# A turned tile's copy and the newer tile's reciprocals change places on VectorE in a four-layer cross-attention kernel

## The chip, the cores and the metric

The kernel runs on the 8 cores of one Trainium2 chip. Each core takes 4 of the 32 sequences and works alone; no core waits for another. The metric is the device time of the slowest core in microseconds (us), the median of three runs. The engines of a core are named as in the profile: PE (TensorE), DVE (VectorE), ACT (ScalarE), POOL (GpSimd) and SP (SyncE, which issues the DMAs).

## The reference, cut to what matters

Four layers follow each other on `x` (128 tokens x 512 per sequence), each with a softmax over scores against a context. Layer 0 attends over the columns of the sequence, layer 1 has 32 heads, layer 2 has 16, layer 3 has 16 with 256 keys each, and an MLP ends the work.

```python
A = softmax(einsum('bct,bcs->bts', Mn, Mm)); x = conv(Wo, einsum('bcs,bts->bct', Ml, A)) + x   # layer 0
attn = softmax(q @ k.T * scale + mask); x = layernorm((attn @ v) @ Wo + bo + x)                # layer 1
attn = softmax(q @ k.T * scale + mask); x = x + tanh(gate) * ((attn @ v) @ Wo.T)               # layer 2
attn = softmax(q @ k.T / 32 + mask); r = rmsnorm((attn @ v) @ out_w + out_b + x)               # layer 3
out = gelu(r @ mlp_w1 + b1) @ mlp_w2 + b2 + x
```

Every softmax here is computed as exponentials, their sums, the reciprocals of the sums and a product. The product with `v` needs the probabilities with the keys on the partitions, so each tile of probabilities is turned (transposed) first.

## The kernel before

Work is cut into tiles of 128 x 512 probabilities: 16 of layer 0 (t = -16 to -1) and 80 of the layers 1 to 3 (t = 0 to 79), the latter in six sessions that begin at t = 0, 16, 32, 40, 48 and 64 (two sequences each). A loop over slots `s` issues for each engine, in an order written out by hand, what belongs to that slot. Each engine runs its own list strictly in order and waits on semaphores.

The way of one tile t through the engines:

- PE makes the scores, four tiles at a time, at slot t (line 810), and DVE takes the row maxima out of PSUM (`maxima`, line 1134; `column_maxima`, line 1058, in layer 0).
- ACT takes the exponentials and their sums at slot t (`exponentials`, line 990).
- DVE takes the reciprocals of the sums, 128 x 1 to 128 x 4 numbers, at slot t+1 (`invert`, line 1141). It waits for ACT's exponentials of tile t (`exp_done`).
- POOL multiplies the tile by them at slot t+1 (`normalise`, line 1293). It waits for `recip_done`. Behind each `normalise` POOL's list holds a number of `w_lo` differences (line 165), the low parts of the weights.
- PE turns the tile at slot t+3 (`turn_probs`, line 820; `TURN = 3`) into one of three PSUM banks `t_mm`, which projections use too. It waits for `scaled` (POOL) and for the bank to be free (`mm_kept`).
- ACT (line 974, 52 tiles) or DVE (`keep_turned`, line 1148, 44 tiles) copies the turned tile from PSUM to SBUF at slot t+3, as the table `TURNED_BY_ACT` says. It waits for PE (`mm_done`) and frees the bank.
- PE multiplies with the values (lines 830, 852, 864) some slots later.

So in slot s DVE's list holds, in this order: maxima, `invert(s-1)`, `keep_turned(s-3)` where DVE has that tile, then the rest of the slot: the finish of a layer's output, low parts of split outputs, copies of projections (`keep`) and the rounding of weights (`w_hi`, line 158), for which POOL's `w_lo` waits.

Of the kernel before, what the change touches and what calls it, by code (L numbers as in the profile page):

```python
# [64 lines left out]
def at_least(engine, sem, count):  # L65

    if count > 0:
        engine.wait_ge(sem, count)
# [301 lines left out]
def nth(t):  # L370

    return t + L0_TILES + 1


def together(t):

    return (t + L0_TILES) // TOGETHER + 1
# [109 lines left out]
def layers(core, out):  # L487
# [22 lines left out]
    with ExitStack() as stack:  # L510
# [56 lines left out]
        def tile_at(s, lag):  # L567
            return [s - lag] if -L0_TILES <= s - lag < TILES else []

        def column_tile(t):  # L570

            return divmod(t + L0_TILES, QT)

        def heads(t):
            return HEADS_OF[tile(t)[1]] if t >= 0 else 1
# [8 lines left out]
        def max_slot(t):  # L584

            return t - (1 if t % TOGETHER else 0)
# [9 lines left out]
        def turned_by_act(t):  # L596
            return TURNED_BY_ACT[tile(t)[0] if t >= 0 else -1][t % TOGETHER]
# [6 lines left out]
        def weighed_together(s):  # L604

            return [n * TOGETHER - L0_TILES for n, slot in enumerate(WEIGHED_AT) if slot == s]

        def units_weighed(s):
            return [u for u in range(UNITS) for first in weighed_together(s) if first <= unit_end(u) < first + TOGETHER]

        def columns_weighed(s):
            return [column_tile(first)[0] for first in weighed_together(s) if first < 0]

        def outs_at(s):
            return [u for u in range(UNITS) if out_slot[u] == s]
# [419 lines left out]
        def _(dve):  # L1035
# [19 lines left out]
            def column_maxima(t):  # L1055
                dve.wait_ge(scored, nth(t))
                at_least(dve, exp_done, nth(t - RING))
                dve.tensor_reduce(out=neg_max[:, t % RING, 0:1], in_=sc[t % TOGETHER][:, :], axis=AX.X, op=ALU.max, negate=True).then_inc(max_done, 1)

            def column_finish(b):  # L1060
                dve.wait_ge(weighed, b + 1)
                dve.wait_ge(l0.fold_kept, 2)
                dve.scalar_tensor_tensor(core.x[:, b, :], o_ps[:, :], l0.bol[:, 0:1], core.x[:, b, :], ALU.add, ALU.add).then_inc(o_kept, 1)
# [56 lines left out]
            def maxima(t):  # L1120
                _, layer, group, b, _ = tile(t)
                H = HEADS_OF[layer]
                mask = (core.mask1, core.mask2, core.mask3)[layer - 1][:, group * G + b, :]
                if t == 0:
                    dve.wait_ge(l0.masks_loaded, 3 * 16)
                    jobs.wait_made(dve, mm_done, [("Mn", -1, B - 1)])
                if t == FIRST[2]:
                    dve.wait_ge(l0.masks_made, 4)
                dve.wait_ge(scored, nth(t))
                dve.wait_ge(exp_done, nth(t - RING))  # L1130
                dve.memset(carrier[:, t % 4:t % 4 + 1], 0.0)
                for n in range(H):
                    cols = slice(n * BANK // H, (n + 1) * BANK // H)
                    last = dve.tensor_tensor_reduce(out=masked[:, t % RING, cols], in0=sc[t % TOGETHER][:, cols], in1=mask, scale=-1.0, scalar=-MASKED,  # L1134
                                                    op0=ALU.add, op1=ALU.min, accum_out=neg_max[:, t % RING, n:n + 1])
                last.then_inc(max_done, 1)

            def invert(t):
                H = heads(t)
                dve.wait_ge(exp_done, nth(t))  # L1140
                dve.reciprocal(recip[:, t % RING, 0:H], total[:, t % RING, 0:H]).then_inc(recip_done, 1)  # L1141

            def keep_turned(t):
                job = ("t", t)
                k = jobs.bank(job)
                dve.wait_ge(mm_done, jobs.done(job))
                at_least(dve, weighed, together(t - TURNED))
                dve.tensor_copy(probsT[:, t % TURNED, :], mm[k][:, :]).then_inc(mm_kept[k], 1)  # L1148

            def split_output(u):  # L1150
                dve.wait_ge(o_hi_done, u + 1)
                dve.tensor_tensor(oT[1][:, :, :].rearrange("p c t -> p (c t)"), o_ps[:, :],
                                  as_f32(oT[0][:, :, :].rearrange("p c t -> p (c t)")), ALU.subtract).then_inc(o_kept, 1)
# [48 lines left out]
            def context_stats(e):  # L1202
                n = e - 2
                dve.wait_ge(c_loaded, 16 * (n + 1))
                dve.memset(carrier[:, 6:7], 0.0)
                for b in range(G):
                    dve.bn_stats(c_stats[:, b, :], c_norm[:, b, :]).then_inc(c_stats_done, 1)
                dve.wait_ge(c_stats_done, G * (n + 1))
                dve.memset(carrier[:, 7:8], 0.0)
                for b in range(G):  # L1210
                    dve.bn_aggr(c_mv[:, b, :], c_stats[:, b, :]).then_inc(c_aggregated, 1)
                dve.wait_ge(c_aggregated, G * (n + 1))
                dve.tensor_scalar(c_veps[:, :], c_mv[:, :, 1], EPS[2], None, ALU.add).then_inc(c_var_ready, 1)
# [14 lines left out]
            for s in range(-L0_TILES - 2, SLOTS):  # L1228
                for t in tile_at(s, 0):
                    if t < 0:  # L1230
                        column_maxima(t)
                for t in range(max(0, s), min(s + 2, TILES)):
                    if max_slot(t) == s:
                        maxima(t)
                for t in tile_at(s, 1):
                    invert(t)
                for t in tile_at(s, TURN):
                    if not turned_by_act(t):
                        keep_turned(t)
                for b in columns_weighed(s):  # L1240
                    column_finish(b)
                for u in units_weighed(s):
                    split_output(u)
                for u in outs_at(s - 1):
                    finish_norm(u)
                for job in jobs.slots.get(s, []):
                    if job[0] == "o":
                        finish(job[1] * G + job[2])
                    elif job[0] != "t":
                        keep(job)  # L1250
                for what, e in norms.get(s, []):
                    if what == "stats":
                        context_stats(e)
                    else:
                        context_norm(e, what)
                for name, reader in splits.get(s, []):
                    if name not in HI_BY_ACT:
                        if reader:
                            dve.wait_ge(mm_done, jobs.done(reader))
                        if name == ("kv1", 0):  # L1260

                            dve.wait_ge(l0.cleared, 3)
                        stream.make_hi(dve, name)

                for what, b, w in L0_NORMS.get(s + L0_TILES, []):
                    if what == "stats":
                        column_variance(b, w)
                    elif what == "norm_by_dve":
                        column_norm(b, w)
                if s + L0_TILES == L0_MASKS[0]:  # L1270
                    dve.wait_ge(l0.masks_loaded, 3 * 16)
                    dve.tensor_scalar(core.mask2[:, :, :], l0.raw2[:, :, :], 0.0, MASKED, ALU.is_equal, ALU.mult).then_inc(l0.masks_made, 1)
                if s + L0_TILES == L0_MASKS[1]:
                    dve.wait_ge(l0.masks_loaded, 3 * 16)
                    dve.tensor_scalar(core.mask3[:, :, 0:P], l0.raw3[:, :, :], 0.0, MASKED, ALU.is_equal, ALU.mult).then_inc(l0.masks_made, 1)
                if s + L0_TILES == L0_MASKS[2]:
                    dve.memset(core.mask3[:, :, P:], 0.0).then_inc(l0.masks_made, 1)
                if s + L0_TILES == 2:

                    dve.wait_ge(l0.made, 2)  # L1280
                    dve.tensor_reduce(out=core.own_half[:, :], in_=identity[:, :].rearrange("p (r o d) -> p o r d", r=4, o=2), axis=AX.XY,
                                      op=ALU.add).then_inc(l0.masks_made, 1)
                    dve.wait_ge(l0.masks_made, 1)
                    dve.wait_ge(l0.aux_ready, 3)
# [133 lines left out]
```

## Time and profile before

| | |
|---|---|
| median of 3 runs | 408.64 us (408.09 to 409.56) |
| the profiled execution's own time | 408.58 us |
| its span on the slowest core (core 2) | 406.7 us |
| spans of the 8 cores | 401.5 to 406.7 us |
| mean granted TensorE clock of the 8 cores | 0.991 to 0.999 |
| PE busy | 382.7 us (94%), 3276 matmuls |
| DVE busy | 264.5 us (65%), 1044 instructions |
| ACT busy | 227.0 us (56%), 758 instructions |
| POOL busy | 238.4 us (59%), 218 instructions |

1.9 us of the execution's time lie outside the span. Busy time is the sum of an engine's instructions on the slowest core; an engine's idle time counts only where something that sets the end waits for it. In a timeline row the bracket at the end tells how long the engine stood idle before the instruction and what released it.

### The profile page before, as it was taken

How to read it: one execution, taken by the hardware profiler on the slowest of the kernel's cores; microseconds unless marked ns; L12 is line 12 of the kernel's file. 1: busy time of each engine (PE TensorE's matmuls, PEld its weight loads, DVE VectorE, ACT ScalarE, POOL GpSimd, SP SyncE). 2: the span in 40 equal slices, each digit the busy share in tenths (PEclk: the TensorE clock that was granted, in tenths of full speed). 3: DMA queues.
4: the chain of work that ended last, by engine and by line, in shares of the span. 5: the costliest groups of instructions: out<-in, count | busy, mean ns of one | idle time of the engine just before them, and what ended most of it. 6: DMA issues, size and time to landing. Idle time of an engine off the chain costs nothing.

```text
span 406.7 us, 9365 instructions; the slowest of 8 cores (401.5 to 406.7 us)
## 1 busy us (share of the span) xinstructions
PE 382.7 (94%) x3276; PEld 323.5 (80%) x3276; DVE 264.5 (65%) x1044; ACT 227.0 (56%) x758; POOL 238.4 (59%) x218
## 2 busy tenths in 40 slices
PE   5799999798999998989999999999999999999996
PEld 4456778587887797778898889887778998989885
DVE  3786655878899779747523756577695599591302
ACT  2669537889896867577616566659375341111100
POOL 3457873859875455887703643987887555852000
PEclk9899999899999999999999999999999999999999
DMA  7501737113311000242310100311302033330002
GB/s 208 187 2 52 193 106 157 52 54 106 110 50 53 2 2 2 103 184 105 116 40 2 54 0 2 106 56 52 131 2 83 24 105 103 105 104 2 0 2 103
DMA packets 9518, 29.65 MB, mean 73 GB/s; under 512 B 1152, under 2 KB 1280, under 8 KB 9472
## 3 DMA queue, kind: packets, MB, share of 16 engines
q1 hardware_dynamic: 9328, 29.04, 22.2%
q8 instruction: 27, 0.44, 0.4%
q14 instruction: 19, 0.16, 0.1%
q10 hardware_dynamic: 144, 0.02, 0.0%
HBM read 28.00 MB, written 1.05 MB: 71 GB/s over the span
## 4 chain that ended last, share of the span: by engine, by line
PE 73%; POOL 9%; DVE 7%; issue 6%; ACT 3%; DMA 1%; DVEq 0%; ACTq 0%; POOLq 0%
PE t_mm L72 14%; PE t_mm L74 14%; PE t_mm L73 13%; PE t_mm L820 8%; PE t_sc L810 3%; POOL w_lo L165 3%; POOL t_probs L1293 3%; PE t_sc L72 3%; PE t_sc L74 3%; PE t_sc L73 3%; PE t_o L864 2%; PE t_o L830 2%; DMA stage<-in_ctxT 1%; POOL cT_lo L165 1%; ACT t_probs L990 1%
## 5 line engine op out<-in xcount | busy, mean ns | idle before, releaser
L1293 POOL TENSOR_TENSOR t_probs<-t_probs,t_recip 128x512 f32<-128x512 f32 x96 | 102.3, 1072 | 70.9 <-DVE t_recip L1141 70.7
L990 ACT ACTIVATE t_probs<-t_masked,t_neg_max 128x128 f32<-128x128 f32 (+1 forms) x256 | 106.2, 419 | 19.0 <-DVE t_neg_max L1134 18.9
L165 POOL TENSOR_TENSOR w_lo<-stage,w_hi 128x512 fp32r<-128x512 f32 (+1 forms) x75 | 99.7, 1349 | 25.5 <-DVE w_hi L158 19.1
L1134 DVE CUSTOM_DVE_ANT_0 t_masked<-t_sc,mask 128x128 f32<-128x128 f32 (+1 forms) x256 | 67.2, 318 | 3.2 <-issue 3.1
L820 PE MATMUL t_mm<-identity,t_probs 128*128 128x128 f32 x384 | 57.8, 279 | 6.3 <-POOL t_probs L1293 6.1
L820 PEld LDWEIGHTS t_mm<-identity,t_probs 128*128 128x128 f32 x384 | 43.1, 141 | 19.6 <-POOL t_probs L1293 9.1
L974 ACT ACTIVATE t_probsT<-t_mm 128x512 f32<-128x512 f32 x52 | 30.7, 590 | 32.7 <-PE t_mm L820 31.8
L990 ACT ACTIVATION_READ_ACCUMULATOR t_probs<-t_masked,t_neg_max 128x1 f32 x256 | 48.9, 191 | 0.0
L72 PE MATMUL t_mm<-xT_hi,w_hi 128*128 128x256 f32 x160 | 46.9, 293 | 0.8 <-DVE xT_lo L1087 0.7
L74 PE MATMUL t_mm<-xT_hi,w_lo 128*128 128x256 f32 x160 | 45.1, 282 | 0.0
L73 PE MATMUL t_mm<-xT_lo,w_hi 128*128 128x256 f32 x160 | 45.1, 282 | 0.0
L1148 DVE COPY t_probsT<-t_mm 128x512 f32<-128x512 f32 x44 | 29.4, 671 | 7.8 <-PE t_mm L820 7.6
L72 PEld LDWEIGHTS t_mm<-xT_hi,w_hi 128*128 128x128 f32 x160 | 30.6, 191 | 1.9 <-DVE xT_lo L1087 1.1
L158 DVE CAST w_hi<-stage 128x512 fp32r<-128x512 f32 (+1 forms) x39 | 28.6, 783 | 4.8 <-DMA stage<-in_weights 4.8
L73 PEld LDWEIGHTS t_mm<-xT_lo,w_hi 128*128 128x128 f32 x160 | 30.6, 192 | 0.1
L74 PEld LDWEIGHTS t_mm<-xT_hi,w_lo 128*128 128x128 f32 x160 | 30.6, 191 | 0.0
L446 ACT ACTIVATE t_h<-t_sc,cols 128x256 f32<-128x256 f32 (+1 forms) x16 | 9.2, 573 | 33.0 <-PE t_sc L74 27.3
L72 PE MATMUL t_mm<-cT_hi,w_hi 128*128 128x256 f32 x72 | 21.4, 298 | 1.4 <-POOL cT_lo L165 1.0
L1141 DVE RECIPROCAL t_recip<-t_total 128x4 f32<-128x4 f32 (+2 forms) x96 | 15.8, 165 | 8.1 <-ACT t_probs L990 7.7
L1134 DVE DVE_READ_ACCUMULATOR2_ANT t_neg_max<- 128x1 f32 x256 | 21.0, 82 | 0.0
L156 ACT ACTIVATE w_hi<-stage 128x512 fp32r<-128x512 f32 x36 | 20.4, 624 | 0.9 <-DMA stage<-in_weights 0.9
L73 PE MATMUL t_mm<-cT_lo,w_hi 128*128 128x256 f32 x72 | 20.4, 283 | 0.0
(188 smaller groups left out, 945.0 us busy)
## 6 DMA issues: line engine op xcount, KB each, us to landing
stage<-in_weights SPq DMA_DIRECT2D x37, 512.0 KB, 3.3
stage<-in_ctxT SPq DMA_DIRECT2D x4, 512.0 KB, 4.7
l_c_sb<-in_ctx SPq DMA_DIRECT2D x4, 256.0 KB, 5.7
x_cur<-in_x SPq DMA_DIRECT2D x4, 256.0 KB, 6.4
t_r<-in_ctx SPq DMA_DIRECT2D x2, 512.0 KB, 6.8
out<-t_probsT SPq DMA_DIRECT2D x4, 256.0 KB, 2.0
t_rows<-in_rows SPq DMA_DIRECT2D x1, 896.0 KB, 8.9
t_rows<-in_rows SPq DMA_DIRECT2D x1, 768.0 KB, 7.9
```

The costliest lines, as they stand in the source:

```text
L72: pe.matmul(out, w_hi, m_hi, start=first, stop=False)
L73: pe.matmul(out, w_hi, m_lo, start=False, stop=False)
L74: return pe.matmul(out, w_lo, m_hi, start=False, stop=last)
L156: engine.activation(hi, source(self.stage(n)), ACT.Copy).then_inc(self.hi_done[1], 1)
L158: engine.tensor_copy(hi, source(self.stage(n))).then_inc(self.hi_done[0], 1)
L165: pool.tensor_tensor(lo, source(self.stage(n)), as_f32(hi), ALU.subtract).then_inc(self.lo_done, 1)
L820: last = pe.transpose(mm[k][:, n * P:(n + 1) * P], probs[:, t % RING, n * P:(n + 1) * P], identity[:, :])
L974: act.activation(probsT[:, t % TURNED, :], mm[k][:, :], ACT.Copy).then_inc(mm_kept[k], 1)
L990: last = act.activation(probs[:, t % RING, cols], masked[:, t % RING, cols], ACT.Exp, scale=-1.0, bias=neg_max[:, t % RING, n:n + 1], accu ...
L1134: last = dve.tensor_tensor_reduce(out=masked[:, t % RING, cols], in0=sc[t % TOGETHER][:, cols], in1=mask, scale=-1.0, scalar=-MASKED, op0= ...
L1148: dve.tensor_copy(probsT[:, t % TURNED, :], mm[k][:, :]).then_inc(mm_kept[k], 1)
L1293: pool.tensor_tensor(p, p, recip[:, t % RING, 0:H].unsqueeze(2).to_broadcast([P, H, BANK // H]), ALU.mult).then_inc(scaled, 1)
```

## The change

In every slot DVE's list has `keep_turned(s-3)` ahead of `invert(s-1)` rather than behind it. Both keep their own waits. It concerns the slots whose turned tile is DVE's and which have a tile s-1: 42 of them. Nothing else moves, no instruction is added or taken away, and the lists of the other engines stay as they are.

```diff
@@ -1232,11 +1232,11 @@
                 for t in range(max(0, s), min(s + 2, TILES)):
                     if max_slot(t) == s:
                         maxima(t)
-                for t in tile_at(s, 1):
-                    invert(t)
                 for t in tile_at(s, TURN):
                     if not turned_by_act(t):
                         keep_turned(t)
+                for t in tile_at(s, 1):
+                    invert(t)
                 for b in columns_weighed(s):
                     column_finish(b)
```

## Rows read from the trace of the kernel before

**Rows 1.** The page: PE in 40 slices of the span, and the chain that ended last.
```profile
PE   5799999798999998989999999999999999999996
PE 73%; POOL 9%; DVE 7%; issue 6%; ACT 3%; DMA 1%; DVEq 0%; ACTq 0%; POOLq 0%
```

**Rows 2.** The page's groups: count, busy, mean ns, idle before, releaser.
```profile
L1293 POOL TENSOR_TENSOR t_probs<-t_probs,t_recip 128x512 f32<-128x512 f32 x96 | 102.3, 1072 | 70.9 <-DVE t_recip L1141 70.7
...
L820 PE MATMUL t_mm<-identity,t_probs 128*128 128x128 f32 x384 | 57.8, 279 | 6.3 <-POOL t_probs L1293 6.1
...
L1148 DVE COPY t_probsT<-t_mm 128x512 f32<-128x512 f32 x44 | 29.4, 671 | 7.8 <-PE t_mm L820 7.6
```

**Rows 3.** Timeline (start us, us, engine, line, operation): PE, a wait for a bank.
```profile
126.05 0.47 PE L72 MATMUL t_mm<-w_hi,cT_hi 128*128 128x512 f32 x1 [0.49 <-DVE t_probsT L1148]
```

**Rows 4.** Timeline of DVE, then POOL, around tile 7; PE turning tile 11.
```profile
87.78 0.66 DVE L1148 COPY t_probsT<-t_mm 128x512 f32<-128x512 f32 x1
88.35 0.91 DVE L158 CAST w_hi<-stage 128x512 fp32r<-128x512 f32 x1
...
87.94 1.04 POOL L1293 TENSOR_TENSOR t_probs<-t_probs,t_recip 128x512 f32<-128x512 f32 x1 [0.76 <-DVE t_recip L1141]
89.34 1.42 POOL L165 TENSOR_TENSOR w_lo<-stage,w_hi 128x512 fp32r<-128x512 f32 x1 [0.36 <-DVE w_hi L158]
...
99.56 0.63 PE L820 MATMUL t_mm<-identity,t_probs 128*128 128x128 f32 x4 [0.88 <-POOL t_probs L1293]
```

**Rows 5.** Timeline of DVE: a rounding of weights with POOL idle beside it.
```profile
188.72 0.42 DVE L158 CAST w_hi<-stage 128x512 fp32r<-128x512 f32 x1
```

**Rows 6.** Timeline around tile 15: DVE, POOL, PE.
```profile
110.06 0.17 DVE L1141 RECIPROCAL t_recip<-t_total 128x4 f32<-128x4 f32 x1
...
110.57 1.03 POOL L1293 TENSOR_TENSOR t_probs<-t_probs,t_recip 128x512 f32<-128x512 f32 x1
...
111.66 0.33 PE L820 MATMUL t_mm<-identity,t_probs 128*128 128x128 f32 x1
```

**Rows 7.** Timeline of POOL and PE: tile 24, then tile 68.
```profile
135.60 1.04 POOL L1293 TENSOR_TENSOR t_probs<-t_probs,t_recip 128x512 f32<-128x512 f32 x1 [1.85 <-DVE t_recip L1141]
...
136.84 0.41 PE L820 MATMUL t_mm<-identity,t_probs 128*128 128x128 f32 x2
...
281.54 1.04 POOL L1293 TENSOR_TENSOR t_probs<-t_probs,t_recip 128x512 f32<-128x512 f32 x1 [1.30 <-DVE t_recip L1141]
...
282.64 0.55 PE L820 MATMUL t_mm<-identity,t_probs 128*128 128x128 f32 x3
```

**Rows 8.** Timeline around tiles 62 and 63: DVE, then POOL, then PE.
```profile
269.11 0.16 DVE L1141 RECIPROCAL t_recip<-t_total 128x2 f32<-128x2 f32 x1
270.67 0.69 DVE L1148 COPY t_probsT<-t_mm 128x512 f32<-128x512 f32 x1 [1.40 <-PE t_mm L820]
271.27 0.90 DVE L1200 SCALAR_TENSOR_TENSOR t_r<-t_r,t_rstd,t_rows 128x512 f32<-128x512 f32 x1
...
269.35 1.04 POOL L1293 TENSOR_TENSOR t_probs<-t_probs,t_recip 128x512 f32<-128x512 f32 x1 [0.46 <-DVE t_recip L1141]
270.35 2.98 POOL L165 TENSOR_TENSOR w_lo<-stage,w_hi 128x512 fp32r<-128x512 f32 x2
273.72 1.04 POOL L1293 TENSOR_TENSOR t_probs<-t_probs,t_recip 128x512 f32<-128x512 f32 x1 [0.40 <-DVE t_recip L1141]
...
274.82 0.33 PE L820 MATMUL t_mm<-identity,t_probs 128*128 128x128 f32 x1 [0.69 <-POOL t_probs L1293]
```

**Rows 9.** Timeline around tile 75 (DVE, POOL, PE), and PE turning tile 77.
```profile
298.50 0.69 DVE L1148 COPY t_probsT<-t_mm 128x512 f32<-128x512 f32 x1
...
298.57 1.04 POOL L1293 TENSOR_TENSOR t_probs<-t_probs,t_recip 128x512 f32<-128x512 f32 x1 [0.43 <-DVE t_recip L1141]
...
299.66 0.33 PE L820 MATMUL t_mm<-identity,t_probs 128*128 128x128 f32 x1 [0.76 <-POOL t_probs L1293]
...
306.00 0.30 PE L820 MATMUL t_mm<-identity,t_probs 128*128 128x128 f32 x1 [0.16 <-POOL t_probs L1293]
```

## The prediction

> **What bounds the kernel now.** I read first the page's slices and its chain that ended last. PE is at 9 tenths or more nearly everywhere from the third slice on, and the chain lies on PE for 73%, with 9% on POOL and 7% on DVE [rows 1]. So the time is PE's own work, and a change outside PE counts only where it makes a gap on PE longer or shorter. Second, the groups: POOL's scaling of the tiles stood idle 70.7 us in all for DVE's reciprocals, PE's turning only 6.1 us for POOL, and the 44 copies on DVE waited 7.6 us for PE [rows 2]. The first number is large and mostly harmless: a tile is turned three slots after its exponentials and has time in hand. Third, therefore, the timelines of DVE, POOL and PE side by side, tile by tile: for each of the 42 tiles t whose reciprocals change places with the copy of tile t-2, I looked at when POOL began to scale, when it ended, and when PE began to turn. The difference of the last two is the slack. Where PE waits, it begins 0.05 us behind POOL's end: 298.57 + 1.04 = 299.61 against 299.66 [rows 9]. Slack below is counted beyond that 0.05.
>
> **What the swap does in one slot.** DVE's next instruction begins 0.57 us after the start of a copy (87.78 to 88.35) [rows 4], 0.60 us in another slot [rows 8]. I take 0.58. Reciprocals take 0.17 us, and the next instruction starts some 0.09 us behind their start. So where the turned tile is already there when DVE comes to the slot, the copy starts 0.09 us earlier, the reciprocals 0.58 us later, and all that stands behind the two on DVE stays in its place. POOL starts to scale 0.24 us after the start of the reciprocals (269.11 to 269.35) [rows 8], so it too is 0.58 us later if it was waiting for them. Where the turned tile is not there yet, the reciprocals now wait for PE as well: this is an added wait. Queued behind it on DVE are the reciprocals of tile s-1 alone that were not so before (the rest of the slot stood behind the copy already), and for them waits POOL's scaling, with POOL's low parts of the weights queued behind it.
>
> **What it removes.** A bank is free 0.09 us earlier. PE waited for a bank that a DVE copy held only once for long, 0.49 us in front of 126.05 [rows 3]. The gain there is 0.09 us. In slots where DVE stood waiting for ACT's exponentials the copy now fills that wait, and DVE gains up to 0.58 us; but DVE is not what PE waits for behind those slots, so I count nothing (at most 0.5 us in all, the length of that bank wait).
>
> **What it adds, tile by tile.** Of the 42 tiles 34 have slack over 0.58 us (PE is then still at projections, which hide it), or a scaling that POOL's own queue held longer than that, or lie in layer 0 (below). The other eight:
>
> - Tile 7. Scaling starts 87.94, would start at 88.51 and end at 89.55. Behind it `w_lo` started at 89.34 [rows 4] and moves by 0.21. From there POOL has no gap until PE's wait for tile 11 at 99.56, so PE is 0.21 us later there. The delay of turning tile 7 itself (about 0.4) goes into a PE gap at 93.66 that DVE's maxima set, and into the 0.88 us at tile 11.
> - Tile 15. Reciprocals at 110.06 move to 110.64, scaling from 110.57 to 110.88 or 110.89; PE turned it at once (110.57 + 1.03 against 111.66) [rows 6]: 0.32 us.
> - Tiles 24, 27, 39 and 68. POOL had been waiting for the reciprocals in all four. Slack at tile 24: 136.84 less 136.64, less 0.05, is 0.15 us, and at tile 68: 282.64 less 282.58, less 0.05, is 0.01 us [rows 7]. The two in between have 0.38 and 0.24. The costs are 0.58 less slack: 0.43, 0.20, 0.34 and 0.57 us.
> - Tile 62, the one with the added wait. Its reciprocals stood at 269.11, while the copy in the same slot came only at 270.67, after 1.40 us of waiting for PE [rows 8]. Now the copy goes first: reciprocals at 271.27, scaling at 271.51 rather than 269.35, 2.16 us later. Turning tile 62 has the time. But behind that scaling POOL's list holds two `w_lo` (2.98 us), and behind these the scaling of tile 63, which POOL had reached 0.40 us early [rows 8]. It moves by 2.16 - 0.40 = 1.76 us, and PE was already waiting for it at 274.82 [rows 8]: 1.76 us. DVE's work in this stretch hangs on PE (the copy at 270.67 waited for it), so earlier delays are not swallowed here.
> - Tile 75. The copy at 298.50 was itself just released by PE and can't go earlier, so reciprocals start at 299.08 and scaling at 299.32 rather than 298.57: 0.75 us. PE was waiting, slack 0.01 [rows 9]: 0.74 us. The scalings and `w_lo` behind it fill POOL without a gap up to PE's turning of tile 77 at 306.00, which moves alike [rows 9].
>
> In layer 0 (tiles -13, -5, -1 and others) I count nothing: up to 0.4 us at a place, all ahead of a 2 us gap of PE at 76.6 that the landing of a DMA sets. After 306 PE runs to its end without a gap, so nothing is won back there: the last slices of PE are all 9 up to the last [rows 1].
>
> The sum: 0.21 + 0.32 + 0.43 + 0.20 + 0.34 + 1.76 + 0.57 + 0.74 = 4.57 us, less 0.09, is 4.48 us. From the profiled execution's own 408.58 us this gives 413.06 us, and since that execution lies 0.06 us from the median of the runs, I predict 413.1 us.
>
> **A rule weighed against the trace.** The `w_hi` rounding that stands behind the copy in slot 8 took 0.91 us beside POOL's scaling [rows 4] and 0.42 us with POOL idle [rows 5], so the two disturb each other; a copy out of PSUM beside the same scaling stayed at 0.66 us [rows 4]. Before, the scaling ran beside the copy; after, it runs beside what stands behind the copy. The Trainium skill ("SBUF — State Buffer", summary of rules for kernel authors) says that where DVE uses both its ports, or has two SBUF inputs, and POOL reads SBUF, the second to issue is blocked until the first has finished. By that rule scaling of tile 7 would wait for the first rounding too, some 0.3 us more at tile 11, and the sum would be 4.8 us; the trace agrees as far as the 0.91 against 0.42 goes. From the rows alone I bound this effect at 0.49 us (0.91 - 0.42) for a tile where an SBUF operation follows the copy, which is so at tiles 7 and 62, and at nothing where it reads PSUM. At tile 62 one `w_lo` is relieved of the same neighbour, so that there it may as well be a loss as a gain.
>
> **The rivals.**
>
> - The delays are swallowed. PE has gaps of 0.7 to 1.0 us of other causes at 134.7, 163.2 and 182.2, and the ones at 274.82 and 299.66 [rows 8, 9]. If DVE and POOL reach these points at a time that PE doesn't set, each gap eats what has piled up. For it: POOL stands idle and ahead of PE in places (the 70.7 us). Against it: followed back, each of these gaps begins at a PE instruction shortly before. If only the gaps up to 182.2 swallow, 1.76 + 0.57 + 0.74 = 3.07 us are left, 411.7 us. If all do, the 0.74 us of tile 75 alone are left, 409.3 us, which is no change that can be told.
> - The earlier copies pay. PE waits for banks in more places than the profile names, because a wait for two semaphores is put down to one. The place is a projection behind a turned tile, as at 126.05 [rows 3]; the price is 0.09 us in each of 42 slots, 3.8 us if each stood on the path, and it decides the sign only if more than about 40 of them did, against the 4.57 us. With one seen, and the slots where DVE filled a wait for ACT, I give it 0.5 us and none of the added delays: 408.1 us. This one ends at or below the time before.
> - The added wait spreads. If the scaling is also blocked by DVE's SBUF operations (0.49 us each at tiles 7, 62 and in front of tile 77) and layer 0's delays come through (0.4 us), the sum is 4.48 + 1.9 = 6.4 us: 415.0 us.
>
> **How the numbers follow.** Forecast (411.9 to 414.2 us): 0.55. Spreading wait (414.2 to 415.8): 0.12. Swallowed up to 182.2 (410.2 to 411.9): 0.17. Swallowed throughout (408.8 to 410.2): 0.10. Copies pay (407.0 to 408.8): 0.06. The range 410.0 to 415.3 us holds the first three and a part of the edges, about 0.83. A measurement of this kernel can tell about 0.3%, that is 1.2 us. Slower by more than that, over 409.9 us: 0.86. Within it: 0.11. Faster: 0.03.
>
> **What would show it.** In the changed kernel's timelines: the reciprocals start 0.58 us after a copy's start in nearly all 42 slots; PE's gap before turning tile 63 is about 2.4 us rather than 0.69; the idle time of the turning for POOL is 9 us or more rather than 6.1; PE's busy time is unchanged and its span longer by the gaps; DVE's wait for ACT at the reciprocals falls. I am wrong if the gap at tile 63 stays under 1 us, if PE's other gaps shrink by what was added ahead of them, or if the gap at 126 shrinks by much more than 0.1 us.

## The result, and the profile after

The changed kernel takes 414.20 us, the median of 6 runs (413.05 to 416.68), beside 408.44 us (407.92 to 409.62) for the kernel before on the same chip. The ratio of the two is 1.015, with a 95% interval of 1.0125 to 1.0176: 6.2 us more, between 5.1 and 7.2. (In some executions of every kernel here the cores of one die run at a lower clock from start to end; the ratios leave these executions out.) The profiled execution took 413.78 us, its span is 411.9 us on core 0. Forecast were 413.1 us and a sum of 4.48 us.

The page of the changed kernel, the rows that answer to [rows 1] and [rows 2], with the counts and busy times of the engines:

```profile
span 411.9 us, 9365 instructions; the slowest of 8 cores (407.6 to 411.9 us)
...
PE   6799999698999898989999999988989999999996
...
PE 65%; issue 10%; DVE 9%; POOL 9%; ACT 5%; DMA 1%; DVEq 0%; ACTq 0%; POOLq 0%
...
L1293 POOL TENSOR_TENSOR t_probs<-t_probs,t_recip 128x512 f32<-128x512 f32 x96 | 103.3, 1082 | 79.2 <-DVE t_recip L1141 79.0
...
L820 PE MATMUL t_mm<-identity,t_probs 128*128 128x128 f32 x384 | 58.2, 279 | 10.6 <-POOL t_probs L1293 9.3
...
L1148 DVE COPY t_probsT<-t_mm 128x512 f32<-128x512 f32 x44 | 30.1, 686 | 12.3 <-PE t_mm L820 11.8
```

POOL waits for the reciprocals 8.3 us more (70.7 to 79.0), as a swap that delays 42 of them must show, and most of this is harmless. What counts is the next line: PE's turning of tiles waits 9.3 us for POOL rather than 6.1. The copies on DVE wait for PE 11.8 us rather than 7.6; those are the added waits. PE's share of the chain that ended last falls from 73 to 65%.

The slot of tile 62, core 0: DVE's timeline, then POOL's, then PE's (the same place as [rows 8]):

```profile
272.83 0.69 DVE L1148 COPY t_probsT<-t_mm 128x512 f32<-128x512 f32 x1 [1.22 <-PE t_mm L820]
273.43 0.16 DVE L1141 RECIPROCAL t_recip<-t_total 128x2 f32<-128x2 f32 x1
273.51 0.73 DVE L1200 SCALAR_TENSOR_TENSOR t_r<-t_r,t_rstd,t_rows 128x512 f32<-128x512 f32 x1
...
273.67 1.47 POOL L1293 TENSOR_TENSOR t_probs<-t_probs,t_recip 128x512 f32<-128x512 f32 x1 [2.36 <-DVE t_recip L1141]
275.10 2.54 POOL L165 TENSOR_TENSOR w_lo<-stage,w_hi 128x512 fp32r<-128x512 f32 x2
277.58 2.05 POOL L1293 TENSOR_TENSOR t_probs<-t_probs,t_recip 128x512 f32<-128x512 f32 x2
...
278.69 0.33 PE L820 MATMUL t_mm<-identity,t_probs 128*128 128x128 f32 x1 [2.40 <-POOL t_probs L1293]
```

The reciprocals stand 0.60 us behind the start of the copy, which waited 1.22 us for PE. POOL's scaling of tile 62 waited 2.36 us for them. It then did its two `w_lo`, and the scaling of tile 63 came last: PE stood still for 2.40 us ahead of tile 63, where it had stood 0.69 us [rows 8]. The sum of the prediction, 0.69 + 1.76 = 2.45 us, meets this. One detail differs: the scaling of tile 62 lay beside DVE's operation with two SBUF inputs (L1200) and took 1.47 us rather than 1.04, and the two `w_lo` behind it took 2.54 us rather than the 2.98 of [rows 8].

The other places, as the start of PE's turning on cores 3, 4 and 7. Each row is what this place adds to the distance from the kernel before:

| place | PE starts later by (us) | forecast |
|---|---|---|
| tile 7, left at tile 11 | 0.33 to 0.35 | 0.21 |
| tile 15 | 0.33 to 0.36 | 0.32 |
| bank at 126 | -0.14 to -0.26 | -0.09 |
| tile 24 | 0.48 to 0.51 | 0.43 |
| tile 27 | 0.23 | 0.20 |
| tile 28 | -0.25 | nothing |
| tile 39 (cores 3 and 4) | 0.36 to 0.39 | 0.34 |
| tile 40 | -0.20 | nothing |
| tile 63 | 1.69 | 1.76 |
| tile 68 | 0.44 to 0.61 | 0.57 |
| tile 69 | -0.16 | nothing |
| tile 75 | 0.77 to 0.79 | 0.74 |

All eight places are there at about the forecast size. After tiles 27, 39 and 68 the next tile gives 0.16 to 0.25 us back. The middles of the column add to 4.0 us, and they miss one row, which the next view shows.

Busy times of each engine between 272 and 281 us; columns: stretch, its length, PE, PE's weight load, DVE, ACT, POOL, each with its count, then the granted TensorE clock, the share of the DMA engines and GB/s. First the kernel before on core 2, its slowest, then the changed kernel on cores 0, 1 and 4:

```profile
272.00:281.00 9.00, 7.97 (x111) 6.15 (x112) 7.29 (x43) 8.21 (x27) 6.45 (x6) 1.00 0.17 61
```

```profile
272.00:281.00 9.00, 6.09 (x83) 4.52 (x86) 5.27 (x28) 6.21 (x21) 6.74 (x6) 1.00 0.17 60
272.00:281.00 9.00, 6.61 (x94) 4.75 (x94) 4.49 (x29) 5.89 (x20) 7.05 (x7) 0.81 0.18 58
...
272.00:281.00 9.00, 7.86 (x73) 5.89 (x74) 4.53 (x22) 6.43 (x22) 4.82 (x5) 0.81 0.17 61
```

On seven of the eight cores of the changed kernel the mean granted clock of this stretch is 0.81; core 0 is the eighth. In the kernel before it is 1.00 on all eight. PE's timeline on core 4, first of the kernel before and then of the changed one, shows what that does:

```profile
271.49 0.66 PE L820 MATMUL t_mm<-identity,t_probs 128*128 128x128 f32 x4 [0.70 <-POOL t_probs L1293]
...
273.07 1.15 PE L810 MATMUL t_sc<-t_k,t_q 32*128 32x256 f32 x16
274.15 1.08 PE L864 MATMUL t_o<-t_probsT,t_v 128*32 128x128 f32 x32
275.16 1.09 PE L820 MATMUL t_mm<-identity,t_probs 128*128 128x128 f32 x8
```

```profile
272.80 0.66 PE L820 MATMUL t_mm<-identity,t_probs 128*128 128x128 f32 x4 [2.39 <-POOL t_probs L1293]
...
274.38 1.90 PE L810 MATMUL t_sc<-t_k,t_q 32*128 32x256 f32 x16
276.21 1.94 PE L864 MATMUL t_o<-t_probsT,t_v 128*32 128x128 f32 x32
278.07 1.09 PE L820 MATMUL t_mm<-identity,t_probs 128*128 128x128 f32 x8
```

The same 16 matmuls take 1.90 us rather than 1.15, and the same 32 take 1.94 rather than 1.08: shortly behind 2.39 us without work PE ran at the lower of its two levels, 1.2 rather than 2.4 GHz. From L810 to the next turning it is 278.07 - 274.38 = 3.69 us, against 275.16 - 273.07 = 2.09 us: 1.60 us lost, beside the gap. On core 7 it is 1.62 us. On core 1 the lower level began at once and in part lay over a wait of 0.34 us between tiles 63 and 64, and from tile 63 to tile 65 1.16 us were lost. Over the seven cores that lost their clock it is 1.1 to 1.6 us. This was in no term of the forecast. 4.0 us and 1.1 to 1.6 us then stand against the measured 6.2 (5.1 to 7.2). The Trainium skill ("TensorE: Matmul & The Clock Gate", section "What's actually happening") describes the lower level as the default state, which activity lifts. The near doubling of L864 and the restored 1.09 us of the turning behind it agree.

Core 0, the slowest in this execution, kept its clock at this place. What it has instead is a gap of PE near 77 us of 2.4 us rather than 1.6, with a lower clock behind it, 0.63 us lost at tiles 12 and 13 to a late ACT, and a wait of 1.27 us at 184 for low parts of the context. Waits of that last kind stand in the kernel before too, 0.5 to 1.0 us long on cores 1, 2 and 7, so this one need not be the swap's.

### The profile page after: what moved, and what is told of

It is laid out like the page before. It is cut to its first block, busy times and chain, and to the rows that moved or that the text cites. A ratio compares the mean times of both kernels' runs of the same rounds, so it can differ in the third digit from the quotient of the medians.

```text
span 411.9 us, 9365 instructions; the slowest of 8 cores (407.6 to 411.9 us)
## 1 busy us (share of the span) xinstructions
PE 383.1 (93%) x3276; PEld 323.1 (78%) x3276; DVE 264.3 (64%) x1044; ACT 227.4 (55%) x758; POOL 239.0 (58%) x218
## 4 chain that ended last, share of the span: by engine, by line
PE 65%; issue 10%; DVE 9%; POOL 9%; ACT 5%; DMA 1%; DVEq 0%; ACTq 0%; POOLq 0%
PE t_mm L72 13%; PE t_mm L74 12%; PE t_mm L73 12%; PE t_mm L820 6%; POOL t_probs L1293 5%; PE t_sc L72 3%; PE t_sc L74 3%; PE t_sc L73 3%; ACT t_probs L990 3%; POOL w_lo L165 3%; PE t_sc L810 2%; DVE t_masked L1134 2%; PE t_o L864 2%; PE t_o L830 2%; DMA stage<-in_ctxT 1%
## 5 line engine op out<-in xcount | busy, mean ns | idle before, releaser
L1148 DVE COPY t_probsT<-t_mm 128x512 f32<-128x512 f32 x44 | 30.1, 686 | 12.3 <-PE t_mm L820 11.8
L74 PE MATMUL t_mm<-cT_hi,w_lo 128*128 128x256 f32 x72 | 20.5, 284 | 0.0
```

The costliest lines, as they stand in the source:

```text
L74: return pe.matmul(out, w_lo, m_hi, start=False, stop=last)
```

## The experiments

Theory: the loss lies at the eight places where POOL's slack is below the 0.58 us, the largest of them being the added wait at tile 62, and the price of a place is its gap on PE, plus, as the second set of runs was to show, the clock behind a long one. Rivals: each of the 42 delays costs a little (the loss is spread, or, with the other sign, the earlier copies pay); and at tile 62 it is the wait by itself, whatever stands behind it in POOL's list, or the gap's length and not the clock. Interval means the 95% interval of a ratio to the kernel before in the same set of runs.

**One slot alone: tile 62.** The kernel before with the new order where s - 1 is 62.

```diff
+                copy_first = s - 1 == 62
-                for t in tile_at(s, 1):
+                for t in [] if copy_first else tile_at(s, 1):
                     invert(t)
                 for t in tile_at(s, TURN):
                     if not turned_by_act(t):
                         keep_turned(t)
+                for t in tile_at(s, 1) if copy_first else []:
+                    invert(t)
```

> The kernel before, with the copy ahead of the reciprocals in one slot only, that of tile 62 (copy of tile 60). Theory of the queue behind the scaling: the reciprocals wait 2.2 us longer for PE, the two w_lo behind the scaling of tile 62 hold up the scaling of tile 63, PE's gap before turning tile 63 grows from 0.69 to about 2.4 us, and the time is 1.7 us over the kernel before (ratio 1.004). Theory of swallowed delays: the gap grows but later gaps of PE (0.76 us before tile 75) shrink by it, and the time is under 1 us over before. Theory that copies pay: no change.

Measured: 1.0083 (1.0051 to 1.0115), 3.4 us, twice the 1.7 us that was expected. The gap itself came out as foreseen, 2.38 to 2.41 us on each of the eight cores. PE's timeline and window, first on core 4, which kept its clock, then on core 3, which lost it; the first row of each turns tile 63, the last one begins with tile 65:

```profile
272.26 0.66 PE L820 MATMUL t_mm<-identity,t_probs 128*128 128x128 f32 x4 [2.41 <-POOL t_probs L1296]
...
273.84 1.15 PE L810 MATMUL t_sc<-t_k,t_q 32*128 32x256 f32 x16
...
275.93 1.09 PE L820 MATMUL t_mm<-identity,t_probs 128*128 128x128 f32 x8
...
272.00:281.00 9.00, 8.40 (x86) 6.61 (x87) 6.21 (x27) 7.20 (x24) 6.26 (x7) 1.00 0.18 61
```

```profile
273.84 0.66 PE L820 MATMUL t_mm<-identity,t_probs 128*128 128x128 f32 x4 [2.38 <-POOL t_probs L1296]
...
275.88 2.09 PE L810 MATMUL t_sc<-t_k,t_q 32*128 32x256 f32 x16
...
278.98 1.09 PE L820 MATMUL t_mm<-identity,t_probs 128*128 128x128 f32 x8
...
272.00:281.00 9.00, 6.82 (x69) 5.07 (x70) 4.18 (x20) 5.83 (x21) 5.82 (x6) 0.81 0.20 61
```

The lower clock is there again, on seven of eight cores; core 4, which kept it whole, has the shortest span, 404.3 us, against 406.6 to 411.3 us for the other seven. This is the comparison that parts the gap from the clock: one execution, the same program, the same gap. From tile 63 to tile 65 core 4 needs 275.93 - 272.26 = 3.67 us, as all eight cores of the kernel before do, and core 3 needs 278.98 - 273.84 = 5.14 us. The same measure in the other profiles, and the time that is left from the turning of tile 63 to the last instruction:

| kernel | clock kept: tile 63 to 65, to the end (us) | clock lost: tile 63 to 65, to the end (us) |
|---|---|---|
| before | 8 cores: 3.67, 131.9 to 132.2 | none |
| slot of tile 62 alone | 1 core: 3.67, 132.0 | 7 cores: 4.69 to 5.93, 133.0 to 135.0 |
| the same, gap filled by 9 matmuls (below) | 8 cores: 3.73, 132.0 to 132.2 | none |
| changed kernel | 1 core: 3.67, 133.2 | 7 cores: 4.74 to 5.29, 134.4 to 134.8 |
| eight slots alone (below) | 1 core: 3.67, 133.3 | 7 cores: 4.71 to 5.93, 134.3 to 135.9 |
| changed kernel again (below) | 4 cores: 3.67, 133.2 to 133.3 | 4 cores: 4.71 to 5.93, 134.3 to 135.5 |
| changed kernel, gap filled (below) | 8 cores: 3.73, 133.3 to 133.5 | none |

So behind tile 63 the lower clock costs 1.0 to 1.6 us, and 2.1 to 3.0 us by the end on the six cores on which it lasted longer. The loss is still there at the end of the kernel. With 1.7 us for the gap and 1.0 to 1.6 us for the clock the sum is 2.7 to 3.3 us, near the 3.4. A single swapped slot of 42 makes over half of the loss, and the length of its gap doesn't explain its price. This result is where the theory of the clock came from.

**The same slot left out.** The changed kernel with the old order in the slot of tile 62: as above with `copy_first = s - 1 != 62`.

> The changed kernel, with the old order in the slot of tile 62 alone. Queue theory: 1.7 us below the changed kernel, which stood 5.8 us over before, so about 4 us over before (ratio 1.010), and the gap before tile 63 is back at 0.7 us. Swallowed delays: within 0.5 us of the changed kernel, since the other delays grow to fill it.

Measured: 1.0071 (1.0037 to 1.0106), 2.9 us. That is 3.3 us below the changed kernel's 6.2, again more than the gap's 1.7. PE waits 0.94 to 0.97 us ahead of tile 63. PE's timeline and window, core 1:

```profile
273.44 0.66 PE L820 MATMUL t_mm<-identity,t_probs 128*128 128x128 f32 x4 [0.95 <-POOL t_probs L1296]
...
275.02 1.15 PE L810 MATMUL t_sc<-t_k,t_q 32*128 32x256 f32 x16
...
272.00:281.00 9.00, 7.71 (x82) 5.94 (x82) 6.97 (x37) 8.66 (x31) 5.36 (x6) 1.00 0.16 59
```

All eight cores have 1.00 in this stretch. Put in alone or left out alone, the slot is worth 3.3 to 3.4 us.

**The eight slots alone.** As above with `copy_first = s - 1 in (7, 15, 24, 27, 39, 62, 68, 75)`.

> Copy ahead of the reciprocals in the eight slots of tiles 7, 15, 24, 27, 39, 62, 68 and 75 only. If the slack table of the prediction is right, these eight carry the whole loss: 4.5 to 5.8 us over before (ratio 1.011 to 1.014). If the loss is spread over all 42 slots (each copy in front costs DVE something), about 8/42 of 5.8 us, 1.1 us.

Measured: 1.0117 (1.0078 to 1.0155), 4.8 us. Seven of the eight cores have a lower clock between 272 and 281 us, four of them for longer than the other three; core 1 is one of the four:

```profile
272.00:281.00 9.00, 6.95 (x63) 5.06 (x64) 3.23 (x19) 5.81 (x20) 6.07 (x6) 0.62 0.19 60
```

The eight swaps that the slack names bring 4.8 of some 6 us. A loss spread over 42 swaps would have given 1.1 us (6.0 x 8 / 42).

**The other 34 slots.** As above with `not in`.

> Copy ahead of the reciprocals in the other 34 slots only. Slack theory: 0 to 0.5 us over before, no change that can be told. Spread theory: about 4.7 us over. Copies pay: 0.5 to 3 us below before, since here the earlier banks come without the eight delays.

Measured: 1.0026 (1.0004 to 1.0048), 1.1 us slower (0.2 to 2.0). Taken as free, they cost a little, and 4.8 + 1.1 = 5.9 us is the whole. PE's timeline on core 4 shows two of the places:

```profile
271.38 0.66 PE L820 MATMUL t_mm<-identity,t_probs 128*128 128x128 f32 x4 [0.97 <-POOL t_probs L1296]
...
302.31 0.63 PE L820 MATMUL t_mm<-identity,t_probs 128*128 128x128 f32 x4 [0.78 <-DVE t_mv L1181]
```

Tile 63 waits 0.97 us, 0.28 more than the 0.69 of [rows 8]; a later turned tile waits 0.78 us for a bank that DVE's statistics (L1181) hold, where the same place waited 0.20 us before. Where the 0.28 us come from wasn't followed. The 0.95 us at tile 63 in the kernel with tile 62 left out is about the same. Copies that come 0.09 us earlier in 34 slots bring no gain that outweighs this; the rival in which they pay has fallen.

**The same swap with nothing behind it in POOL's list.** The changed kernel, with POOL's weights of slot 63 put off to later slots.

```diff
                 count = LO_PACE[max((e for e in range(len(SESSIONS)) if FIRST[e] <= s), default=-1)][s % 2]
+                if s == 63:
+                    count = 0
                 for name, cut in pending[:count]:
```

> The changed kernel, but POOL does no w_lo in the slot behind the scaling of tile 62; the two move to the next slots that have room. Queue theory: the reciprocals of tile 62 are as late as in the changed kernel, but nothing waits behind them; the gap before tile 63 is under 1 us, the clock stays up, and of the 5.8 us 3.4 go: 2.4 us over before (1.006), the same as with the old order in that slot (1.0071). Rival, that the late reciprocals themselves cost: 1.013 or more.

Measured: 1.0062 (1.0038 to 1.0086), 2.5 us, where 1.006 was expected. The added wait is still there, as POOL's timeline on core 4 shows, followed by PE's:

```profile
267.79 1.47 POOL L1293 TENSOR_TENSOR t_probs<-t_probs,t_recip 128x512 f32<-128x512 f32 x1 [2.35 <-DVE t_recip L1141]
269.92 2.04 POOL L1293 TENSOR_TENSOR t_probs<-t_probs,t_recip 128x512 f32<-128x512 f32 x2 [0.65 <-DVE t_recip L1141]
271.91 2.55 POOL L165 TENSOR_TENSOR w_lo<-stage,w_hi 128x512 fp32r<-128x512 f32 x2
...
271.01 0.66 PE L820 MATMUL t_mm<-identity,t_probs 128*128 128x128 f32 x4 [0.59 <-POOL t_probs L1293]
...
275.51 0.66 PE L820 MATMUL t_mm<-identity,t_probs 128*128 128x128 f32 x4 [0.76 <-POOL t_probs L1293]
```

POOL waited for the reciprocals 2.35 us as in the changed kernel, but with tile 63's scaling next in its list PE waited 0.59 us ahead of tile 63, not 2.40, and 0.76 us once more behind the `w_lo` that had moved. All eight cores have a clock of 1.00 between 272 and 281 us. So the loss of this slot came from what stood queued behind the waiting instruction, not from the wait on tile 62's own way.

**Filling the gap: is it the clock?** The kernel with the slot of tile 62 alone, and PE given matmuls of the identity into the same bank ahead of tile 63 (they do work that nobody reads), first 20 and then 9.

```diff
+    at_least(pe, mm_kept[k], jobs.before(job))
+    if t == 63:
+        for _ in range(20):   # 9 in the second kernel
+            pe.matmul(mm[k][:, 0:P], identity[:, :], identity[:, :], start=True, stop=True)
     pe.wait_ge(scaled, nth(t))
-    at_least(pe, mm_kept[k], jobs.before(job))
```

The edit also puts the wait for the bank ahead of the wait for POOL at every tile. In the kernel with 9 matmuls PE's stretches before tile 62 stay within about 0.1 us of the kernel before on the cores that run undisturbed, so this move costs or gains next to nothing.

> The kernel with the swap in the slot of tile 62 only, and 20 small matmuls (128x128 of the identity, results overwritten) put on PE between its wait for the bank and its wait for tile 63's scaling, so that PE works through most of the 2.4 us gap and tile 63 is turned at the same moment as without them. The kernel with the swap alone measured 1.0083 of before (3.4 us), where the gap accounts for 1.7 us, and showed a granted clock of half speed for 3.4 us right behind the gap on 7 of its 8 cores. Clock theory: with the gap filled the clock stays at full speed there, and the time is 1.7 us over before (1.004). Rival, the second 1.7 us are noise or come from delays of DVE and POOL behind tile 63: the time stays at 1.008.

> As the run with 20 small matmuls in front of turning tile 63, with 9. The 20 took 4.5 us on PE instead of the 2.2 us meant, so that they themselves held tile 63 up by 2.4 us more; its 1.0097 can't part the theories by time, though the half clock behind the gap was gone on all 8 cores. 9 take 2.0 us and end before tile 63's scaling does. Clock theory: no half clock at 273 to 279 us, and 1.7 us over before (1.004) instead of the 3.4 us (1.0083) of the swap in this slot without matmuls. Rival: 1.008.

With 20: 1.0097 (1.0061 to 1.0133), 4.0 us. Each of these fp32 matmuls is two instructions, so 20 are 40, and they lasted 4.6 us: longer than the gap, so they held tile 63 up themselves. The clock at this place was whole on all cores, but the time says nothing by itself. PE's timeline, core 4:

```profile
272.84 4.63 PE L820 MATMUL t_mm<-identity 128*128 128x128 f32 x40
277.31 1.04 PE L823 MATMUL t_mm<-identity,t_probs 128*128 128x128 f32 x8
```

With 9 they fit. PE's timeline and window, core 1:

```profile
271.64 2.17 PE L820 MATMUL t_mm<-identity 128*128 128x128 f32 x18
274.21 0.66 PE L823 MATMUL t_mm<-identity,t_probs 128*128 128x128 f32 x4 [0.40 <-POOL t_probs L1299]
...
275.86 1.15 PE L810 MATMUL t_sc<-t_k,t_q 32*128 32x256 f32 x16
...
272.00:281.00 9.00, 8.17 (x91) 6.67 (x90) 5.51 (x29) 7.14 (x24) 6.20 (x7) 1.00 0.20 61
```

Measured: 1.0046 (1.0029 to 1.0063), 1.9 us. The clock theory asked for 1.004, gap length alone for 1.008. PE got no useful work and tile 63 came no earlier, yet the kernel lost 1.5 us less than with the gap left empty (1.9 against 3.4), and the clock of this stretch is whole on all eight cores, rather than on one. The two ratios come from different chips and their intervals overlap a little, 1.0029 to 1.0063 against 1.0051 to 1.0115. The means over all cores and executions part them. With the slot alone (9 executions) the mean granted clock is 0.989 and the mean span 408.2 us, against 0.993 and 405.0 us for the kernel before on the same chip: 3.1 us more. With the gap filled (12 executions) it is 0.993 and 406.3 us against 0.993 and 404.8 us: 1.5 us more. With the cores of one execution above, this shows that the clock is a cost of its own.

**The same filling in the changed kernel**, beside the changed kernel once more.

> The changed kernel with the same 9 small matmuls in front of turning tile 63. Clock theory: 1.7 us below the changed kernel run beside it, that is about 1.010 of before instead of 1.0145. Rival: no difference between the two.

> The changed kernel again, to stand beside the others on one chip: 1.0125 to 1.0176 of before as measured, with half clock behind the gap at tile 63 on most cores.

Measured: 1.0115 (1.0086 to 1.0144) filled and 1.0142 (1.0120 to 1.0164) unfilled: 4.7 and 5.8 us. That is 1.1 us less where 1.7 was expected, from three and four executions; the intervals overlap, and the mean span over all cores falls by only 0.4 us (409.9 to 409.5), which can't be told from nothing. So this pair of times does not show it. Windows of core 1 filled, and of core 3 unfilled:

```profile
272.00:281.00 9.00, 8.17 (x120) 6.69 (x121) 5.45 (x36) 6.49 (x22) 7.57 (x7) 1.00 0.19 62
```

```profile
272.00:281.00 9.00, 7.15 (x71) 5.31 (x72) 4.21 (x20) 5.95 (x20) 5.51 (x6) 0.81 0.18 59
```

Filled, all eight cores keep their clock here. Unfilled, four of eight lost it, not seven as in the first profile of the same kernel. A drop that comes on some cores and in some executions is a reason why the pair differs by less. Inside the profiles the effect stands: the cores that lost their clock need 1.0 to 2.3 us more from tile 63 to 65 (table above), the filled ones 0.06 us.

**Does the opposite order pay?** If reciprocals that come later cost, perhaps earlier ones gain. The kernel before, with the reciprocals ahead of the maxima too in seven slots.

```diff
+                early = s - 1 in (7, 24, 27, 39, 63, 68, 75)
+                for t in tile_at(s, 1) if early else []:
+                    invert(t)
                 for t in range(max(0, s), min(s + 2, TILES)):
                     if max_slot(t) == s:
                         maxima(t)
-                for t in tile_at(s, 1):
+                for t in [] if early else tile_at(s, 1):
                     invert(t)
```

> The kernel before with the reciprocals ahead of the maxima too, the opposite direction, for tiles 7, 24, 27, 39, 63, 68 and 75 only. PE's gaps before tiles 63 and 75 shrink by 0.4 to 0.5 us each; where slack stood before turning, nothing is won: 0.5 to 1 us below before (0.998). Rival: the maxima come later and ACT with them, no change or 0.5 us over.

Measured: 1.0071 (1.0047 to 1.0096), 2.9 us slower where 0.998 was expected. Timelines of core 4: DVE, ACT, then PE.

```profile
295.60 0.17 DVE L1141 RECIPROCAL t_recip<-t_total 128x2 f32<-128x2 f32 x1 [0.42 <-ACT t_probs L990]
...
296.56 0.51 ACT L990 ACTIVATE t_probs<-t_masked,t_neg_max 128x256 f32<-128x256 f32 x1 [0.99 <-DVE t_neg_max L1134]
...
298.91 0.50 PE L72 MATMUL t_mm<-w_hi,t_oT_hi 128*128 128x512 f32 x1 [0.91 <-DVE t_oT_lo L1152]
```

The gaps it aimed at did shrink (tile 63 from 0.69 to 0.25 us, tile 75 from 0.76 to 0.29). But the reciprocals now waited 0.42 us for ACT's sums with the maxima behind them; ACT waited for these maxima 0.99 us, where it had waited 0.35; its `t_oT_hi` came later, so did DVE's `t_oT_lo`, and PE stood still 0.91 us for it at 298.91, where it hadn't waited before. It is the failing of the change once more: an instruction that must wait, put ahead of one that is ready and is wanted elsewhere. By the starts of PE's turnings, nearly alike on all eight cores, 1.1 us are lost from tile 7 to tile 11, 1.2 us at tiles 27 and 28 and 0.65 us at tiles 75 and 76, and 0.2 us are won at tiles 63 and 64: 2.7 of the 2.9 us.

**A gap of before.** PE's gap at 76.6 us is followed by a lower clock on two of eight cores of the kernel before too (0.79 and 0.80 between 74 and 82 us, on cores 1 and 2). PE's timeline and window of core 2:

```profile
76.60 0.66 PE L752 MATMUL t_mm<-identity,x_cur 128*128 128x128 f32 x4 [2.00 <-DVE x_cur L1063]
...
78.62 0.93 PE L820 MATMUL t_mm<-identity,t_probs 128*128 128x128 f32 x4 [0.92 <-POOL t_probs L1293]
...
74.00:82.00 8.00, 5.08 (x31) 4.61 (x30) 6.39 (x39) 6.83 (x25) 8.00 (x8) 0.80 0.18 66
```

Two tries at it: DVE's statistics two slots later, which should pull its other work forward, and four matmuls of the identity ahead of the transposes behind the gap.

```diff
-NORMS = {2: ((0, 2), (0, 6), (0, 9)), 3: ((1, 1), (1, 2), (1, 4))}
+NORMS = {2: ((0, 4), (0, 6), (0, 9)), 3: ((1, 1), (1, 2), (1, 4))}
```

> The kernel before with the statistics of layer 2's context moved on DVE and POOL from slot 2 to slot 4, so that DVE's reciprocals, maxima and layer 0's last finish don't stand behind the landing of a DMA. The gap of PE at 76 us (1.0 to 2.4 us by core) goes, and with it the half clock at 78 us on the cores that have it: 1.5 to 4 us below before (0.990 to 0.996). Rival: other work of DVE fills the place and the gap only moves, 0.999 to 1.001.

```diff
+                if job == ("x", 1, 1):
+                    at_least(pe, mm_kept[jobs.bank(job)], jobs.before(job))
+                    for _ in range(4):
+                        pe.matmul(to[:, 0:P], identity[:, :], identity[:, :], start=True, stop=True)
```

> The kernel before with 4 small matmuls (0.9 us of PE) in front of the transposes at 76 us, inside the gap of 1.0 to 2.4 us in which PE waits there for DVE. Before, the cores with a gap of 2 us show half clock at 77 to 79 us and those with 1 us don't. Clock theory: the filled gap is 0.1 to 1.5 us, the half clock at 78 us goes on most cores, and the slowest core gains up to 1.7 us: 0.996 to 0.999. Rival, the clock there is not tied to this gap: 1.000.

The first measured 1.0027 (1.0009 to 1.0045), slower where 0.990 to 0.996 was expected. The gap fell to 1.0 us and no core lost its clock there, but the delay came back a few tiles on. PE's timeline, core 4:

```profile
81.94 0.66 PE L820 MATMUL t_mm<-identity,t_probs 128*128 128x128 f32 x4 [1.55 <-POOL t_probs L1293]
...
86.39 0.66 PE L820 MATMUL t_mm<-identity,t_probs 128*128 128x128 f32 x4 [1.09 <-POOL t_probs L1293]
```

The second measured 1.0009 (0.9990 to 1.0029), where 0.996 to 0.999 was expected: no change that can be told. In its profile one core of eight has the lower clock near 78 us. No version tried beats the kernel before.

## Why the prediction held, and the step that missed

- The sign, the time (413.1 against 414.2) and the range hold, and the eight places are those that the slack named: alone they bring 4.8 us, the other 34 swaps 1.1 us.
- POOL's delay of 0.58 us, of which PE feels what its slack doesn't hide: shown at tiles 15, 24, 27, 39, 68 and 75, each within 0.13 us in the table.
- "Tile 62, the one with the added wait", 1.76 us: measured 1.69 on PE, by the queue that the prediction gave. Leaving the `w_lo` out of that slot took the gap from 2.40 to 0.59 us.
- The step that failed is in "Tile 62", at its end: "PE was already waiting for it at 274.82: 1.76 us". The gap was priced by its length alone. It costs its length and the clock behind it, 1.7 and mostly 1.0 to 1.6 us: shown by the cores of one execution with and without the lower clock (5.14 against 3.67 us from tile 63 to 65), by the slot alone (3.4 us), by the slot left out (3.3 us less), and by the filled gap (1.9 us). The sum had no term for it and was 1.7 us short of the 6.2 us. The profile of before held the warning: on core 2 a gap of 2.00 us is followed by a mean clock of 0.80, and the prediction itself forecast a gap of about 2.4 us. No rival had it either: "the added wait spreads" came near in size (6.4 us) by other causes.
- Next in size, "34 have slack" and cost nothing: they cost 1.1 us (0.2 to 2.0), by 0.28 us at tile 63 and by a bank held by the statistics (0.78 us rather than 0.20). The other way, up to 0.25 us came back behind tiles 27, 39 and 68: at tile 27 of core 3 PE's next instruction began 0.70 us behind the start of the turning before, and 0.43 us behind it after.
- Swallowed delays: they were not, but at tile 7, where the gap at 93 took a part, as the prediction said. It left 0.34 us rather than 0.21.
- Earlier copies: the bank at 126 gave back 0.14 to 0.26 us (0.09 forecast), and no other place of its kind stands in the table; the bound of 3.8 us was far off.
- The disturbance between POOL and DVE's SBUF operations is real and partial. Scaling of tile 7 took 1.13 us beside the roundings, and that of tile 62 1.47 us beside L1200, rather than 1.04 us; at tile 62 the two `w_lo` behind won back 0.44 us, so that in sum nothing was lost, one of the two ways that the prediction had left open. The Trainium skill ("SBUF — State Buffer", summary of rules for kernel authors) would have the scaling blocked until L1200 has finished, 0.57 us behind the scaling's start (273.51 + 0.73 against 273.67); 0.43 us were measured, so the trace agrees in part.

Left open: where the 0.28 us at tile 63 come from; why core 0 kept its clock behind the same 2.4 us; how much the filling is worth in the changed kernel (0 to 2 us by the intervals); and the rest between the 5.1 to 5.6 us that are traced and the 6.2 us measured, which lies within the interval.

## What to carry to other kernels

Price a swap on a helper engine tile by tile by the slack of the one who waits, and then by what is queued behind each instruction that now waits: one slot of 42 made over half of this loss, because two low parts of weights (`w_lo`) and the next tile's scaling stood behind it. Among instructions that are ready, the short one for which another engine waits goes first; one that would still have to wait goes behind those that are ready, and a swap in either direction lost here. And a gap on PE is to be priced at its length and at the clock behind it. Here a gap of 2.4 us brought the lower clock on 25 of 32 cores, for mostly 1.0 to 1.6 us on top of the 1.7 us, while the gap of 1.5 us at tile 75 in the changed kernel brought it on none of 8; look at the granted clock behind the gap, on every core.

## What the runs showed of the hardware

- The granted clock between 272 and 281 us fell below 0.9 on 7, 7, 7 and 4 of 8 cores in the four profiles that leave PE idle for 2.38 to 2.41 us ahead of tile 63 (the changed kernel, the slot of tile 62 alone, the eight slots, the changed kernel again), and on none of 8 in the others, the three with the gap filled among them. Filling it with 2.17 us of matmuls was enough.
- Shortly behind such a gap sixteen matmuls of L810 took 1.71 to 2.09 us rather than 1.15, and 32 of L864 up to 1.94 rather than 1.08.
- An fp32 matmul of the identity by the identity, 128x128, is two instructions of some 0.12 us (40 in 4.63 us).
- In the changed kernel PE stood idle 1.53 to 1.54 us ahead of tile 75 on all eight cores, and the granted clock behind it stayed whole on all eight.
- The same program doesn't lose its clock on the same cores each time: 7 of 8 in one profile, 4 of 8 in another.
